# First cross attention: a key tile one step earlier, the output projection in step 0, the context's statistics a sequence at a time

## The chip, the cores and the metric

The kernel runs on one core of a Trainium2 chip. The metric is the device time of one execution in microseconds (us). A core has five engines that run side by side and meet only at semaphores: TensorE (PE; its weight loads are PEld), VectorE (DVE), ScalarE (ACT), GpSimd (POOL) and SyncE (SP, which issues transfers).

## The reference

A decoder of two layers works on x, 8 sequences of 112 rows and 256 columns. Its parts follow each other: self attention with rotary positions, cross attention, a mixture of Kronecker experts, a second self attention, a second cross attention, and a last block with its own mixture of experts. The change touches the first cross attention alone, 16 heads of 64:

```
def _L0_xattn_ref(x, latents, mask, ...):      # x: the context, 8 x 375 rows; latents: the normed stream
    xn, ln = layernorm(x), layernorm(latents)
    q  = ln @ Wq
    kv = concat([xn @ Wkv, ln @ Wkv], axis=1)  # 375 + 112 = 487 keys and values
    qn, kn = rmsnorm(q, qn_g) * scale, rmsnorm(k, kn_g)
    attn = softmax(where(mask, qn @ kn^T, -max))
    return (attn @ v) @ Wout + bout            # the caller adds it to the stream
```

## The kernel before

A phase of the kernel is a set of five instruction lists, one an engine, written out in full. TensorE's results go through the 8 banks of PSUM as a ring: the n-th tile of the list takes bank n modulo 8, and waits until that bank's last tile has been read out (`Ring`, `step_tiles`). The order in `step_tiles` must be TensorE's order.

The first cross attention is cut into sections. The build section (`FIRST`) makes keys, values and query of sequence 0. Section 0, sections 1 to 6 (`MIDDLE`) and section 7 run the heads of one sequence each, and all but the last also build the next sequence beside it; sections from 1 on add the output of the sequence before to the stream (`tail`). Every section has 10 steps (`ALL`). Steps 0 to 7 take two heads each: scores (L960), then on VectorE the mask and row minimum (L855), on ScalarE the exponential (L759), on VectorE the division (L819), then TensorE turns the weights (L1000) one step later, ScalarE and VectorE copy one head each out of PSUM (L777, L882), and in steps 3, 5, 7 and 9 four heads at a time are multiplied by the values (L990); VectorE keeps the result in `oT` (L825).

What is built are five tiles, m = 0 to 4: keys and values of the 112 latent rows (0), the query (1), and three chunks of 125 context rows (2, 3, 4). A tile is normed by VectorE (`normalise`, L810), turned by TensorE (table `TURN`), scaled on its way out of PSUM by ScalarE (L751), and multiplied by the weights: `KEY` gives the step of its key product, `VALUE` that of its value product (L940, four matmuls each; a float32 matmul shows as two records). A key product has a chain behind it: ScalarE squares it (L783), VectorE copies it to `kn` and sums the squares (L893, L896, L900), GpSimd takes the inverse root (L719), VectorE multiplies (L871, in the step after `KEY`, ahead of that step's copies and divisions), TensorE turns it back (table `BACK`), ScalarE copies it to `kT` (L769). VectorE and GpSimd run their lists strictly in order, so a wait in one step holds all that is listed behind it.

In step 1 of sections 1 to 7, TensorE projects the last sequence's output (L974, 8 matmuls) and VectorE adds bias and stream and takes the next norm's statistics (L906 on). Tile 4's x is turned in step 6, its keys are made in step 7, its values come in step 8 and its keys are turned back in step 9, between the two halves of the last value product. The build section also takes the mean and variance of all 21 context chunks of sequences 1 to 7: three in each of steps 1 to 7 (L844), then 21 aggregations (L915), and section 0 begins only when GpSimd has the inverse deviations (L730).

Of the kernel before, what the change touches and what calls it, by code (L numbers as in the profile page):

```python
# [26 lines left out]
ALU = mybir.AluOpType  # L27
# [3 lines left out]
B, T, D = 8, 112, 256  # L31
C = 375
CT = 125
# [3 lines left out]
EPS = 1e-5  # L37
# [150 lines left out]
BEFORE = {"rope": 0, "cross": B, "kron": 2 * B, "scaled": 3 * B, "mha": 4 * B}  # L188
# [405 lines left out]
def phase_cross_attention_normed(nc, env, ahead):  # L594
    ctx = ExitStack()
    with ctx:
        sb, sem = tools(nc, ctx, "cross")
        DH, NT = 64, C // CT
# [3 lines left out]
        wq, wkv, wo, bo, rows_in, mask_in = (ahead[n] for n in ("w_q", "w_kv", "w_out", "b_out", "ctx", "mask"))  # L602
        qk_gamma = sb("qk_gamma", [128, 1])
        stats = sb("stats", [128, B * NT, 6])
# [25 lines left out]
        s_divided, s_oT, s_more = sem("divided"), sem("oT"), sem("more_stats")  # L630
        HALVES = [slice(0, DH), slice(DH, 128)]
        KEY_CHUNKS = [slice(c * CT, c * CT + (CT if c < NT else T)) for c in range(NT + 1)]
        MORE = (B - 1) * NT

# [4 lines left out]
        TURNED = [0, 2, 3, 4]  # L641


        TURN = {0: [0], 2: [2], 3: [3], 6: [4]}
        BACK = {3: 0, 5: 1, 6: 2, 8: 3, 9: 4}
        KEY = {0: 0, 2: 1, 3: 2, 5: 3, 7: 4}
        VALUE = {1: 0, 4: 2, 6: 3, 8: 4}
        ALL = STEPS + 2

        def step_tiles(i, s, heads_too, build, tail):  # L650

            names = []
            if heads_too:
                names += [("S", i, 2 * s), ("S", i, 2 * s + 1)] * (s < STEPS)
            if build:
                names += [("xT", i, c) for c in TURN.get(s, [])]
            if tail:
                names += [("out", i)] * (s == 1)

            back = [("kT", i, BACK[s], j) for j in range(2) if build and s in BACK]  # L660
            names += back * (s < ALL - 1)
            if heads_too:
                names += [("O", i, (s - 3) // 2)] * (s >= 3 and s % 2 == 1)
            names += back * (s == ALL - 1)
            if heads_too:
                names += [("PT", i, 2 * s - 2), ("PT", i, 2 * s - 1)] * (1 <= s <= STEPS)
            if build:
                names += [("mm", i, KEY[s], j) for j in range(2) if s in KEY]
                names += [("mm", i, VALUE[s], j) for j in range(2, 4) if s in VALUE]
            return names  # L670
# [14 lines left out]
        def count(seq, each, k):  # L685


            t, offset = seq
            return t * (2 * each) + (offset * each + k + 1)
# [17 lines left out]
        @block.gpsimd  # L707
        def _(pool):

            inverse_roots(pool, env, BEFORE["cross"] + B - 1, slice(B - 1, B))  # L710
            for i in range(2):
                pool.memset(bias[i][:, C:KEYS], 0.0).then_inc(set_up, 1)

            def section(ring, turn, i, seq, heads_too, build, tail):
                for m in range(TILES * build):

                    n = height[m]
                    pool.wait_ge(s_mean, count(after(seq, 1), TILES, m))
                    pool.tensor_tensor(ssq[0:n, m, 1, :], ssq[0:n, m, 0, :], env.minus_half[0:n, 0:H],  # L719
                                       ALU.pow).then_inc(s_rms, 1)  # L720
                    if tail and m == 0:
                        b = seq[0] * 2 + seq[1] - 1
                        inverse_roots(pool, env, BEFORE["kron"] + b, slice(b, b + 1))
                if tail and heads_too and not build:
                    b = seq[0] * 2 + seq[1] - 1
                    inverse_roots(pool, env, BEFORE["kron"] + b, slice(b, b + 1))
                if build and not heads_too:

                    pool.wait_ge(s_var, 1)
                    pool.tensor_tensor(mv[0:CT, NT:B * NT, 3], mv[0:CT, NT:B * NT, 2],  # L730
                                       env.minus_half[0:CT, 0:(B - 1) * NT], ALU.pow).then_inc(s_rstd, 1)

            program_of(pool, section)

        def turned(m, seq):
# [60 lines left out]
        def _(dve):  # L796
# [37 lines left out]
            def section(ring, turn, i, seq, heads_too, build, tail):  # L834
# [3 lines left out]

                    normalise(0, following)
                for s in range(ALL):  # L840
                    if not heads_too and build and 1 <= s < B:

                        for k in range(NT * s, NT * s + NT):
                            dve.bn_stats(stats[0:CT, k, :], rows_in[:, k, :]).then_inc(s_more, 1)  # L844
                    if heads_too and s < STEPS:
                        if s == 0:
                            dve.wait_ge(s_bias, count(seq, 1, 0))
                        for u in (2 * s, 2 * s + 1):
                            src = ring.wait_full(dve, ("S", i, u), turn)

                        dve.tensor_copy(waited[:, s:s + 1], src[0:1, 0:1])
                        for u in (2 * s, 2 * s + 1):

                            src = ring.bank(("S", i, u))
                            dve.tensor_tensor_reduce(out=P[u % 4][:], in0=src[0:T, 0:KEYS], in1=bias[par][:],  # L855
                                                     scale=1.0, scalar=BIG, op0=ALU.add, op1=ALU.min,
                                                     accum_out=low[:, u:u + 1])\
                                .then_inc(ring.free(("S", i, u)), 1)
                    for m in TURN.get(s + 1, []) * build:

                        if m >= 3:
                            ring.wait_full(dve, ("xT", i, TURNED[TURNED.index(m) - 2]), turn)
                        normalise(m, following)
                    if build and s - 1 in KEY:
                        m = KEY[s - 1]
# [18 lines left out]
                        divide(seq, s)  # L884
                    if heads_too and s >= 3 and s % 2 == 1:
                        keep(ring, turn, i, seq, (s - 3) // 2)
                    if build and s in KEY:
                        m = KEY[s]
                        n = height[m]
                        for j in range(2):  # L890
# [8 lines left out]

                        dve.tensor_scalar(ssq[0:n, m, 0, :], ssq[0:n, m, 0, :], 1.0 / DH, 1e-16, ALU.mult, ALU.max)\  # L900
                            .then_inc(s_mean, 1)
                    if tail and s == 1:
                        b = seq[0] * 2 + (seq[1] - 1)
                        xb = env.x[:, bass.ds(b, 1), :].rearrange("p a d -> p (a d)")
                        src = ring.wait_full(dve, ("out", i), turn)
                        dve.tensor_tensor(res[:], bo[:], src[0:T, 0:D], ALU.add).then_inc(ring.free(("out", i)), 1)  # L906
                        ring.wait_read(dve, ("out", i), turn)
                        dve.tensor_tensor(xb, xb, res[:], ALU.add).then_inc(s_res, 1)
                        if b < B - 1:
                            dve.wait_ge(s_res, b + 1)  # L910
                            take_statistics(dve, env, BEFORE["kron"] + b, b, 1.0, EPS)
                if build and not heads_too:
                    dve.wait_ge(s_more, MORE)
                    for k in range(NT, B * NT):
                        last = dve.bn_aggr(mv[0:CT, k, 0:2], stats[0:CT, k, :])  # L915
                    last.then_inc(s_more, 1)
                    dve.wait_ge(s_more, MORE + 1)
                    dve.tensor_scalar(mv[0:CT, NT:B * NT, 2], mv[0:CT, NT:B * NT, 1], EPS, None, ALU.add)\
                        .then_inc(s_var, 1)
                    dve.wait_ge(s_rstd, 1)  # L920
                    dve.wait_ge(set_up, 2)


            normalise(0, (0, 0))
            take_statistics(dve, env, BEFORE["cross"] + B - 1, B - 1, 1.0 + EPS, EPS * EPS)
# [4 lines left out]
        def _(pe):  # L930
# [21 lines left out]
            def section(ring, turn, i, seq, heads_too, build, tail):  # L952
                par = seq[1] % 2
                following = after(seq, 1)
                for s in range(ALL):
# [8 lines left out]
                    for m in TURN.get(s, []) * build:  # L964
# [1 line left out]
                        pe.wait_ge(s_xn, count(following, len(TURNED), TURNED.index(m)))  # L966
                        transposes(pe, env, out, xn[TURNED.index(m) % 2], height[m], 128, KC)\
                            .then_inc(ring.full(("xT", i, m)), 1)
                    if tail and s == 1:

                        out = ring.wait_free(pe, ("out", i), turn)
                        pe.wait_ge(s_oT, count(after(seq, -1), 1, 0))
                        for k in range(8):
                            last = pe.matmul(out[0:T, 0:D], oT[:, k, :], wo[:, k, :], start=k == 0, stop=k == 7)  # L974
                        last.then_inc(ring.full(("out", i)), 1)
                    if build and s in BACK and s < ALL - 1:
                        turn_back(ring, turn, i, following, BACK[s])
                    if heads_too and s >= 3 and s % 2 == 1:
                        w = (s - 3) // 2
                        out = ring.wait_free(pe, ("O", i, w), turn)  # L980
                        for j in range(2):
                            if build and s == ALL - 1 and j == 1:
                                turn_back(ring, turn, i, following, BACK[s])
                            for a in range(2):
                                ring.wait_read(pe, ("PT", i, 4 * w + 2 * j + a), turn)
                            for c in range(NT + 1):
# [21 lines left out]
                        multiply(ring, turn, i, following, m, (0, 1))  # L1008
                    if build and s in VALUE:
                        multiply(ring, turn, i, following, VALUE[s], (2, 3))  # L1010
                if build and not heads_too:
                    turn_back(ring, turn, i, following, TILES - 1)
                if build:

                    ring.wait_read(pe, ("kT", i, TILES - 1, 1), turn)

            program_of(pe, section)
# [1840 lines left out]
```

## Time and profile before

| | us |
|---|---|
| three runs | 1314.81, 1326.12, 1325.95 (median 1325.95) |
| the profiled execution | 1317.5 |
| its span in the trace | 1315.7 |
| busy in the span: PE / DVE / ACT / POOL | 1144.4 / 850.5 / 607.7 / 267.6 |

The first cross attention reaches from about 198 to 744 us in the span. A timeline line has the start, the duration and the instruction; in square brackets stands the idle time of the engine before it and what ended that. Ends of matmuls are modelled and overlap the next by about 0.1 us, so distances between starts are safer than sums of durations. The granted clock is 1.00 when TensorE has its full 2.4 GHz and 0.50 at 1.2 GHz.

### The profile page before, as it was taken

What the parts mean: (1) busy time and instruction counts of PE and PEld (TensorE: products, weight loads), DVE (VectorE), ACT (ScalarE), POOL (GpSimd) and SP (SyncE); (2) the same over time, 40 slices, a digit from 0 to 9 for tenths busy, and PEclk for the clock granted to TensorE, in tenths of its full rate; (3) what the DMA queues carried; (4) which work ended last, traced back from release to release, by engine and by line L of the source; (5) the groups of instructions that cost most, each with busy time, mean ns of one, the idle gap of its engine ahead of it and who ended that gap; (6) DMA issues with size and microseconds to landing.
All of it is one profiled execution on the core that took longest, in us unless ns stands there. A gap on an engine that the chain in (4) does not pass through costs nothing. (4 is left out here: it accounts for less than half of the span.)

```text
span 1315.7 us, 27802 instructions
## 1 busy us (share of the span) xinstructions
PE 1144.4 (87%) x10990; PEld 808.9 (61%) x10990; DVE 850.5 (65%) x2188; ACT 607.7 (46%) x1838; POOL 267.6 (20%) x316
## 2 busy tenths in 40 slices
PE   6999988799999999999999798886987877697692
PEld 3566653466666666656566688885665655466692
DVE  4766646576767676767677468336877888655225
ACT  2454534354545454545454464223657778532000
POOL 2313213321212121212121100003021122302303
PEclk9999989899999999999999889875798999697796
DMA  6700000000000000000000321001320000192212
GB/s 209 196 1 1 1 1 1 1 1 1 1 1 1 1 1 1 1 1 1 1 1 1 143 83 67 2 3 36 101 83 25 1 2 1 33 373 84 91 48 63
DMA packets 32523, 54.86 MB, mean 42 GB/s; under 512 B 3247, under 2 KB 27308, under 8 KB 31388
## 3 DMA queue, kind: packets, MB, share of 16 engines
q1 hardware_dynamic: 30700, 50.34, 11.4%
q0 software_dynamic: 768, 1.84, 0.5%
q8 instruction: 89, 1.46, 0.5%
q10 hardware_dynamic: 928, 0.92, 0.2%
q14 instruction: 38, 0.31, 0.1%
HBM read 48.50 MB, written 4.59 MB: 40 GB/s over the span
## 5 line engine op out<-in xcount | busy, mean ns | idle before, releaser
L719 POOL TENSOR_TENSOR cross_rms<-cross_rms,minus_half 125x16 f32<-125x16 f32 (+1 forms) x40 | 116.0, 2901 | 346.9 <-DVE cross_rms L900 346.9
L940 PE MATMUL psum<-cross_w_kv,cross_xT 128*125 128x512 f32 x384 | 172.9, 594 | 0.0
L759 ACT ACTIVATE cross_P<-cross_P,cross_row_min 112x487 f32<-112x487 f32 x128 | 88.5, 693 | 109.2 <-DVE cross_row_min L855 109.2
L940 PEld LDWEIGHTS psum<-cross_w_kv,cross_xT 128*125 128x125 f32 x384 | 68.5, 188 | 70.5 <-issue 70.5
L871 DVE TENSOR_TENSOR cross_kn<-cross_kn,cross_rms 125x512 f32<-125x512 f32 (+1 forms) x80 | 51.7, 688 | 79.0 <-POOL cross_rms L719 79.0
L492 PE MATMUL psum<-rope_w_qkv,rope_xT 128*112 128x512 f32 x192 | 91.8, 615 | 4.9 <-DMA rope_w_qkv<-in_L_attn_w_qkv 2.7
L1898 ACT ACTIVATE over_P<-psum,over_minus_max 125x112 f32<-125x112 f32 x256 | 86.2, 371 | 0.0
L960 PEld LDWEIGHTS psum<-cross_kT,cross_qT 64*112 64x112 f32 x1024 | 59.5, 175 | 41.3 <-issue 38.6
L893 DVE COPY cross_kn<-psum 125x512 f32<-125x512 f32 (+1 forms) x80 | 54.2, 688 | 40.6 <-ACT cross_squares L783 40.6
L855 DVE CUSTOM_DVE_ANT_0 cross_P<-psum,cross_mask_bias 112x487 f32<-112x487 f32 x128 | 79.5, 656 | 0.3 <-issue 0.3
L783 ACT ACTIVATE cross_squares<-psum 125x512 f32<-125x512 f32 (+1 forms) x80 | 47.9, 598 | 63.6 <-PE psum L940 63.6
L960 PE MATMUL psum<-cross_kT,cross_qT 64*112 64x125 f32 (+1 forms) x1024 | 70.8, 277 | 1.4 <-DVE cross_whole L832 0.8
L1000 PE MATMUL psum<-ident,cross_P 112*125 112x112 f32 (+1 forms) x512 | 67.5, 275 | 4.5 <-DVE cross_P L819 4.5
L1947 DVE TENSOR_REDUCE over_max<-psum 125x4 f32<-125x448 f32 x96 | 55.2, 616 | 18.9 <-PE psum L2082 18.8
L940 PE MATMUL psum<-cross_w_kv,cross_lT 128*112 128x512 f32 x128 | 59.6, 611 | 7.0 <-ACT cross_lT L751 7.0
L1000 PEld LDWEIGHTS psum<-ident,cross_P 112*125 112x125 f32 (+1 forms) x512 | 56.9, 177 | 10.2 <-issue 5.3
L990 PE MATMUL psum<-cross_PT,cross_v 125*64 125x112 f32 (+1 forms) x1024 | 60.4, 267 | 1.8 <-ACT cross_PT L777 1.5
L313 POOL TENSOR_TENSOR rope_qk<-rope_qk,rope_rot 112x512 f32<-112x512 f32 x32 | 40.6, 1270 | 97.8 <-DVE rope_rot L404 97.7
L990 PEld LDWEIGHTS psum<-cross_PT,cross_v 125*64 125x64 f32 (+1 forms) x1024 | 50.7, 138 | 12.6 <-issue 6.5
L1898 ACT ACTIVATION_READ_ACCUMULATOR over_P<-psum,over_minus_max 125x1 f32 x256 | 57.9, 226 | 0.0
L492 PEld LDWEIGHTS psum<-rope_w_qkv,rope_xT 128*112 128x112 f32 x192 | 32.4, 182 | 41.5 <-issue 33.8
L819 DVE TENSOR_SCALAR cross_P<-cross_P,cross_recip 112x487 f32<-112x487 f32 x128 | 54.8, 470 | 2.3
(310 smaller groups left out, 2436.9 us busy)
## 6 DMA issues: line engine op xcount, KB each, us to landing
moe_w<-in_w SPq DMA_DIRECT2D x10, 1024.0 KB, 12.4
moe_more_w<-in_w SPq DMA_DIRECT2D x6, 1024.0 KB, 13.2
rope_w_qkv<-in_L_attn_w_qkv SPq DMA_DIRECT2D x3, 1024.0 KB, 10.7
cross_ctx<-in_ctx SPq DMA_DIRECT2D x1, 3000.0 KB
over_ctx<-in_ctx SPq DMA_DIRECT2D x1, 3000.0 KB
cross_w_kv<-in_L_xattn_Wkv SPq DMA_DIRECT2D x1, 2048.0 KB
kron_b_up_then_router<-in_B_up SPq DMA_DIRECT2D x1, 2048.0 KB, 7.8
kron_a_up_then_a_down<-in_A_up SPq DMA_DIRECT2D x1, 2048.0 KB, 13.4
```

Source lines behind the costliest of these rows:

```text
L492: last = pe.matmul(out[0:T, :], xT[n % 2][:, k, :], wq[:, k, j * 512:(j + 1) * 512], start=k == 0, stop=k == KC - 1)
L719: pool.tensor_tensor(ssq[0:n, m, 1, :], ssq[0:n, m, 0, :], env.minus_half[0:n, 0:H], ALU.pow).then_inc(s_rms, 1)
L759: act.activation(P[u % 4][:], P[u % 4][:], ACT.Exp, bias=low[:, u:u + 1], scale=-1.0, accum_out=sums[:, u:u + 1]).then_inc(s_exp, 1)
L819: dve.tensor_scalar(P[u % 4][:], P[u % 4][:], rs[:, u:u + 1], None, ALU.mult)\
L855: dve.tensor_tensor_reduce(out=P[u % 4][:], in0=src[0:T, 0:KEYS], in1=bias[par][:], scale=1.0, scalar=BIG, op0=ALU.add, op1=ALU.min, accum ...
L893: dve.tensor_copy(kn[m % 2][0:n, j * 512:(j + 1) * 512], ring.bank(("mm", i, m, j))[0:n, :])\
L940: last = pe.matmul(out[0:n, :], turned(m, seq)[:, k, 0:n], w[:, k, j * 512:(j + 1) * 512], start=k == 0, stop=k == KC - 1)
L960: last = pe.matmul(out[a][0:T, keys], qT[par][rows, s, :], kT[par][rows, s, keys], start=True, stop=True)
L990: last = pe.matmul(out[rows, j * T:(j + 1) * T], v[par][0:n, c, u, :], PT[u % 4][0:n, c * T:(c + 1) * T], start=c == 0, stop=c == NT)
L1000: last = pe.transpose(out[0:n, c * T:(c + 1) * T], P[u % 4][:, c * CT:c * CT + n], env.ident[0:T, 0:T])
L1898: last = act.activation(p[:, i * T:(i + 1) * T], src[0:CT, i * T:(i + 1) * T], ACT.Exp, bias=low[:, at, r, i:i + 1], scale=DH ** -0.5, acc ...
L1947: dve.tensor_reduce(mx[:, slot(b, c), r, :], heads(src[0:CT, 0:4 * T], 4, T), AX.X, ALU.max)\
```

## The change

The tables move tile 4's turn from step 6 to 5, its keys from 7 to 6 (ahead of tile 3's values, which move to 7), and the turns back of tiles 3 and 4 from 8 and 9 to 7 and 8. The projection and its addition move from step 1 to step 0; on TensorE it stands behind the turn of tile 0's x and ahead of tile 0's keys, on VectorE ahead of the block that copies those keys. The context's statistics are now taken for one sequence in each section that builds: one chunk in each of steps 1, 2, 3, the aggregation in step 4, the inverse deviation on GpSimd behind tile 2's inverse norm; the next section waits for them in step 1, ahead of tile 2's norm.

```diff
-        TURN = {0: [0], 2: [2], 3: [3], 6: [4]}
-        BACK = {3: 0, 5: 1, 6: 2, 8: 3, 9: 4}
-        KEY = {0: 0, 2: 1, 3: 2, 5: 3, 7: 4}
-        VALUE = {1: 0, 4: 2, 6: 3, 8: 4}
+        TURN = {0: [0], 2: [2], 3: [3], 5: [4]}
+        BACK = {3: 0, 5: 1, 6: 2, 7: 3, 8: 4}
+        KEY = {0: 0, 2: 1, 3: 2, 5: 3, 6: 4}
+        VALUE = {1: 0, 4: 2, 7: 3, 8: 4}
...
             if tail:
-                names += [("out", i)] * (s == 1)
+                names += [("out", i)] * (s == 0)
...
# GpSimd, behind tile m's inverse norm
+                    c = seq[0] * 2 + seq[1] + 2
+                    if m == 2 and c < B:
+                        rows = slice(c * NT, c * NT + NT)
+                        pool.wait_ge(s_var, 0 + c)
+                        pool.tensor_tensor(mv[0:CT, rows, 3], mv[0:CT, rows, 2], env.minus_half[0:CT, 0:NT], ALU.pow)\
+                            .then_inc(s_rstd, 1)
...
# VectorE, at the head of a step
-                    if not heads_too and build and 1 <= s < B:
-                        for k in range(NT * s, NT * s + NT):
-                            dve.bn_stats(stats[0:CT, k, :], rows_in[:, k, :]).then_inc(s_more, 1)
+                    c = seq[0] * 2 + seq[1] + 2
+                    if build and c < B and 1 <= s <= NT:
+                        k = c * NT + s - 1
+                        dve.bn_stats(stats[0:CT, k, :], rows_in[:, k, :]).then_inc(s_more, 1)
+                    if build and c < B and s == NT + 1:
+                        dve.wait_ge(s_more, (c - 1) * (NT + 1) + NT)
+                        for k in range(c * NT, c * NT + NT):
+                            last = dve.bn_aggr(mv[0:CT, k, 0:2], stats[0:CT, k, :])
+                        last.then_inc(s_more, 1)
...
+                        if m == 2 and heads_too:
+                            dve.wait_ge(s_rstd, 0 + following[0] * 2 + following[1])
...
# VectorE: the block of the tail stands ahead of "if build and s in KEY", which moves behind it
-                    if tail and s == 1:
+                    if tail and s == 0:
...
# TensorE
-                    if tail and s == 1:
+                    if tail and s == 0:
                         out = ring.wait_free(pe, ("out", i), turn)
...
-                    if build and s in BACK and s < ALL - 1:
+                    if build and s in BACK:
                         turn_back(ring, turn, i, following, BACK[s])
...
-                            if build and s == ALL - 1 and j == 1:
-                                turn_back(ring, turn, i, following, BACK[s])
```

Gone with them are the 21 aggregations, the one inverse deviation and the waits at the end of the build section.

## Rows read from the trace of the kernel before

**Rows 1.** stretches of one core: engine busy us (instructions), then granted clock, DMA share, GB/s
```profile
377.80:442.80 65.00, 63.59 (x460) 40.56 (x456) 46.20 (x117) 33.33 (x76) 15.06 (x6) 1.00 0.00 1
```

**Rows 2.** timeline of TensorE, head of a middle section: start, us, instruction, idle before
```profile
377.85 1.10 PE L960 MATMUL psum<-cross_kT,cross_qT 64*112 64x125 f32 x16
379.00 0.38 PE L181 MATMUL psum<-ident,cross_xn 112*128 112x112 f32 x2
380.25 3.69 PE L940 MATMUL psum<-cross_w_kv,cross_lT 128*112 128x512 f32 x8 [0.87 <-ACT cross_lT L751]
383.87 1.10 PE L960 MATMUL psum<-cross_kT,cross_qT 64*112 64x125 f32 x16
384.90 3.71 PE L974 MATMUL psum<-cross_w_out,cross_oT 128*112 128x256 f32 x16
```

**Rows 3.** timeline of TensorE, last steps of a middle section
```profile
361.97 1.09 PE L960 MATMUL psum<-cross_kT,cross_qT 64*112 64x125 f32 x16
...
369.07 1.02 PE L181 MATMUL psum<-ident,cross_kn 125*128 125x125 f32 x8
369.92 1.00 PE L1000 MATMUL psum<-ident,cross_P 112*125 112x112 f32 x8
370.76 3.61 PE L940 MATMUL psum<-cross_w_kv,cross_xT 128*125 128x512 f32 x8
...
375.78 1.22 PE L181 MATMUL psum<-ident,cross_kn 125*128 125x125 f32 x8 [0.49 <-DVE cross_kn L871]
```

**Rows 4.** timeline of TensorE, head of section 0, which projects nothing out
```profile
254.84 1.10 PE L960 MATMUL psum<-cross_kT,cross_qT 64*112 64x125 f32 x16
...
263.17 1.07 PE L1000 MATMUL psum<-ident,cross_P 112*125 112x112 f32 x8 [1.38 <-DVE cross_P L819]
```

**Rows 5.** timeline of VectorE, two key tiles in consecutive steps of a middle section
```profile
339.18 1.29 DVE L871 TENSOR_TENSOR cross_kn<-cross_kn,cross_rms 112x512 f32<-112x512 f32 x2 [1.78 <-POOL cross_rms L719]
...
342.19 1.28 DVE L893 COPY cross_kn<-psum 125x512 f32<-125x512 f32 x2
...
347.81 1.29 DVE L871 TENSOR_TENSOR cross_kn<-cross_kn,cross_rms 125x512 f32<-125x512 f32 x2 [1.77 <-POOL cross_rms L719]
...
350.01 0.86 DVE L819 TENSOR_SCALAR cross_P<-cross_P,cross_recip 112x487 f32<-112x487 f32 x2
```

**Rows 6.** timeline of GpSimd: one tile's inverse norms; the context's 21 inverse deviations
```profile
344.88 2.90 POOL L719 TENSOR_TENSOR cross_rms<-cross_rms,minus_half 125x16 f32<-125x16 f32 x1 [5.74 <-DVE cross_rms L900]
...
243.92 3.71 POOL L730 TENSOR_TENSOR cross_mean_var<-cross_mean_var,minus_half 125x21 f32<-125x21 f32 x1 [3.03 <-DVE cross_mean_var L918]
```

**Rows 7.** timeline of TensorE, first scores of section 1, and section 7
```profile
312.88 1.10 PE L960 MATMUL psum<-cross_kT,cross_qT 64*112 64x125 f32 x16 [0.77 <-DVE cross_whole L832]
...
715.48 0.99 PE L990 MATMUL psum<-cross_PT,cross_v 125*64 125x112 f32 x16 [1.53 <-ACT cross_PT L777]
```

**Rows 8.** timeline of TensorE, from the build section into section 0
```profile
227.09 0.40 PE L181 MATMUL psum<-ident,cross_xn 125*128 125x125 f32 x2 [2.98 <-DVE cross_xn L810]
...
241.76 1.51 PE L181 MATMUL psum<-ident,cross_kn 125*128 125x125 f32 x8 [2.25 <-DVE cross_kn L871]
...
248.23 0.61 PE L181 MATMUL psum<-ident,cross_xn 112*128 112x112 f32 x2 [2.32 <-DVE cross_xn L810]
249.71 5.20 PE L940 MATMUL psum<-cross_w_kv,cross_lT 128*112 128x512 f32 x8 [0.87 <-ACT cross_lT L751]
```

**Rows 9.** timeline of VectorE, the context's statistics in the build section
```profile
225.56 1.07 DVE L844 BATCH_NORM_STATS2 cross_stats<-cross_ctx 125x6 f32<-125x256 f32 x3
...
242.14 1.49 DVE L915 BATCH_NORM_AGGREGATE cross_mean_var<-cross_stats 125x2 f32<-125x6 f32 x21
```

**Rows 10.** stretches as in rows 1, around the start of section 0
```profile
224.00:227.00 3.00, 0.12 (x1) 0.00 (x0) 2.91 (x8) 0.60 (x1) 0.06 (x1) 1.00 0.00 0
...
242.80:252.90 10.10, 6.24 (x25) 3.45 (x24) 3.66 (x23) 2.92 (x8) 3.71 (x1) 0.51 0.00 1
...
262.00:270.00 8.00, 6.83 (x46) 4.32 (x48) 6.80 (x17) 4.52 (x11) 0.00 (x0) 1.00 0.00 0
```

More of the change, by code:

```diff
@@ L632, in phase_cross_attention_normed @@
         KEY_CHUNKS = [slice(c * CT, c * CT + (CT if c < NT else T)) for c in range(NT + 1)]
-        MORE = (B - 1) * NT
         TILES = 5
@@ L657, in step_tiles @@
             if tail:
-                names += [("out", i)] * (s == 1)
-            back = [("kT", i, BACK[s], j) for j in range(2) if build and s in BACK]
-            names += back * (s < ALL - 1)
+                names += [("out", i)] * (s == 0)
+            if build:
+                names += [("kT", i, BACK[s], j) for j in range(2) if s in BACK]
             if heads_too:
                 names += [("O", i, (s - 3) // 2)] * (s >= 3 and s % 2 == 1)
-            names += back * (s == ALL - 1)
             if heads_too:
@@ L726, in section @@
                     inverse_roots(pool, env, BEFORE["kron"] + b, slice(b, b + 1))
[L727 to L731, printed above, removed]
             program_of(pool, section)
@@ L840, in section @@
                 for s in range(ALL):
-                    if not heads_too and build and 1 <= s < B:
-                        for k in range(NT * s, NT * s + NT):
-                            dve.bn_stats(stats[0:CT, k, :], rows_in[:, k, :]).then_inc(s_more, 1)
+                    c = seq[0] * 2 + seq[1] + 2
[7 more added lines that the diff above has]
+                        last.then_inc(s_more, 1)
+                        dve.wait_ge(s_more, c * (NT + 1))
+                        dve.tensor_scalar(mv[0:CT, c * NT:c * NT + NT, 2], mv[0:CT, c * NT:c * NT + NT, 1], EPS, None,
+                                          ALU.add).then_inc(s_var, 1)
                     if heads_too and s < STEPS:
                         if s == 0:
+                            dve.wait_ge(set_up, 2)
                             dve.wait_ge(s_bias, count(seq, 1, 0))
@@ L886, in section @@
                         keep(ring, turn, i, seq, (s - 3) // 2)
+                    if tail and s == 0:
+                        b = seq[0] * 2 + (seq[1] - 1)
+                        xb = env.x[:, bass.ds(b, 1), :].rearrange("p a d -> p (a d)")
+                        src = ring.wait_full(dve, ("out", i), turn)
+                        dve.tensor_tensor(res[:], bo[:], src[0:T, 0:D], ALU.add).then_inc(ring.free(("out", i)), 1)
+                        ring.wait_read(dve, ("out", i), turn)
+                        dve.tensor_tensor(xb, xb, res[:], ALU.add).then_inc(s_res, 1)
+                        if b < B - 1:
+                            dve.wait_ge(s_res, b + 1)
+                            take_statistics(dve, env, BEFORE["kron"] + b, b, 1.0, EPS)
                     if build and s in KEY:
@@ L901, in section @@
                             .then_inc(s_mean, 1)
-                    if tail and s == 1:
[L903 to L921, printed above, removed]
             normalise(0, (0, 0))
@@ L1010, in section @@
                         multiply(ring, turn, i, following, VALUE[s], (2, 3))
-                if build and not heads_too:
-                    turn_back(ring, turn, i, following, TILES - 1)
                 if build:
```

## The prediction, made before the changed kernel ran

> **What bounds the kernel now.** I read the stretches by section first, then TensorE's timeline inside a section, then those of the engines that it waits for. Sections 1 to 6 each last 65.0 us and TensorE is busy for 63.6 of them at the full clock, VectorE for 46 [rows 1]: TensorE sets the pace, and what a section can gain is TensorE's 1.4 us of waiting. The reader is to see where these are: 0.87 us in step 0 for tile 0's scaled x [rows 2], and 0.49 us in step 9 for tile 4's normed keys [rows 3]. The rest of the kernel's 1317.5 us isn't touched.
>
> **One chain does the explaining.** After a key product, TensorE gets the normed keys 375.78 - 369.07 = 6.7 us later [rows 3]; VectorE's multiplication begins some 0.8 us earlier, about 5.9 after the product (an estimate: half of the pair's 1.29 [rows 5] and a handover of 0.15). VectorE waits there for GpSimd, whose power takes 2.90 [rows 6], and all that it has listed behind waits too: the copy of a turned head, then the two divisions that release the next turn of weights.
>
> **Part 1: the projection in step 0.** Its 3.71 us [rows 2] now stand where TensorE waited 0.87, so that wait goes; what it needs, the last copy to `oT`, comes before tile 0's norm in VectorE's list, and TensorE turned that at 379.00 without trouble [rows 2]. But in step 1 the projection covered something. Section 0 has no projection and shows the head without it: the second turn of weights starts 263.17 - 254.84 = 8.3 us after tile 0's keys, having waited 1.38 us for the divisions behind the multiplication [rows 4]. TensorE's work between is two scores of 1.03 (383.87 to 384.90), one turn of 0.84 and one product of 3.6, the turn of x 0.3 [rows 2, 3]: 6.8 us, so 1.5 is lost. With the wait for x gone, 1.5 - 0.87 = +0.65 us a section, six times: **+3.9**. VectorE's addition in step 0 fits before tile 0's first squares are ready; nothing else moves with it, and no queue of transfers is passed.
>
> **Part 2: tile 4's keys one step after tile 3's.** The 0.49 goes, and so do the ragged ends of the split value product (transposes of 1.22 instead of the 0.85 between 369.07 and 369.92) [rows 3]: -0.85. What is late next: two key tiles now follow each other, and rows 5 show how that goes, since tiles 1 and 2 do so already in steps 2 and 3: multiplication at 339.18, copies of the next tile only at 342.19, its multiplication at 347.81, its divisions until 350.01 + 0.86 = 350.87 [rows 5]. In steps 2 to 5 scores and a value product of heads lie between and hide it. In steps 6 to 8 less does. Count from the end of tile 3's keys: multiplication at 5.9; tile 4's copies 3.0 behind it, less the 0.3 of a copy to `oT` that step 6 lacks; tile 4's multiplication 5.6 behind those, at 14.2; divisions done 3.06 later, less the mask's 0.3, at 17.0; the bank of the second head's turn is free after one more copy to `oT`, at about 17.5. TensorE comes there much earlier: step 6 takes 1.03 + 0.85 + 0.84 + 3.6 = 6.3; step 7 is the 7.1 of before (361.97 to 369.07) and 0.85 for tile 3's transposes [rows 3]; with tile 4's transposes and the first head's turn that is 6.3 + 7.95 + 0.85 + 0.4 = 15.5. I take 1.8 us of waiting (the estimates in it leave 1.4 to 2.2), net **+0.95** a section, seven times with section 0: **+6.6**.
>
> **Part 3: banks.** Before section 1 TensorE waits 0.77 us for the last bank of `oT` [rows 7], since there the ring starts anew. The product now is the last tile of a section, not third from last. By the order of names the second scores of sections 3, 5 and 7 then fall on its bank, and section 1's don't: -0.8 + 3 x 0.77 = **+1.5**. Section 7 has little to fill its waits (1.53 for one copy [rows 7]); VectorE's addition ahead of its second scores adds about 0.2 more.
>
> **Part 4: statistics.** Three in a step cost 1.07 us and 21 aggregations 1.49 [rows 9]: 0.36 and 0.07 each. A section's share, 1.1 + 0.2 and a sum, stands on VectorE in steps 1 to 4, each time ahead of a multiplication that waits 1.78 or 1.77 for GpSimd [rows 5]: I cost it at nothing; without that cover it would be 1.5 us a section. GpSimd's power over 3 columns is about 0.9 by the slope between 2.90 for 16 and 3.71 for 21 [rows 6]; it waits for VectorE's step 4 with tile 3's norm queued behind it, which isn't due before step 5's product. The norm that waits for it is a section away.
>
> **Part 5: build section.** Section 0's first turn waited 2.32 us for the 21 deviations, tile 4's x 2.98 behind step 5's statistics, its keys 2.25 [rows 8], 7.55 in all. These become three waits of about 2.2 (tile 4's x, now behind step 3's multiplication; tiles 3 and 4's keys: 6.7 of chain less 0.85 + 3.6 of work), so -0.9; 0.7 less of statistics ahead of two norms. From 242.8 to 252.9 the granted clock was 0.51 on average [rows 10], and section 0's first product took 5.20 instead of 3.69 [rows 8, 2]; beside it two sets of transposes lost 0.29 and 0.23 (1.51 for 1.22, 0.61 for 0.38) and the first scores, 1.10 at the full clock, some 0.9. With the clock kept, -2.9: together **-4.5**. If it falls again at the new waits, only -1.6.
>
> **The sum:** 3.9 + 6.6 + 1.5 + 0.2 - 4.5 = +7.7 us on the profiled 1317.5, 1325.2. The median of the runs lies 8.45 above the profiled execution, and one run of the three 2.7 below it; on the median it would be 1333.7. A new set of runs can fall on either level: I say **1329**, which is no change that a measurement can tell (it takes about 1%, 13 us).
>
> **Rivals.** *A, the waits don't come:* the divisions are ready in time, and each section sheds 0.87 + 0.85 = 1.7. 6 x -1.7, -0.85 for section 0, then +1.7 and -4.5 as above: -13.9, 1303.6, or 1312 on the median. Section 0's wait of 1.38 and the spacing in rows 5 speak against it. Chance 0.12.
> *B, only the head waits:* tile 4's chain starts early enough, because squares and copies of step 6 don't queue as in step 3: +3.9 - 7 x 0.85 + 1.7 - 4.5 = -4.9, 1312.6 or 1321. VectorE's order is written out, so I give 0.13.
> *C, the clock falls in the new waits, slower:* the place is steps 7 and 8, where TensorE would now wait about 1.8 in 3.5 us in every section, as it had waited 2.25 at 239.5 before the fall at 242.8 [rows 8, 10]. That fall lasted 10.1 us at half speed; among dense work it costs 5 us. In seven sections: +35 on the sum, 1360 to 1369; it decides against the kernel by 1% as soon as two sections fall. For it: that fall. Against: the wait of 2.98 us up to 227.09 passed at clock 1.00, and so did the 1.38 at 263 [rows 10, 4]. Chance 0.12.
> The Trainium skill has a rule for this, in "TensorE: Matmul & The Clock Gate", section "HAM oscillation": a loop that leaves TensorE idle once in every tile can be throttled again in every tile. By that rule C's 1360 would hold. The trace agrees only in part, since of the waits just named two passed without a fall.
>
> **How the numbers follow.** The forecast has 0.63: 1316 to 1344 (1325 and 1334, each with 1.4 to 2.2 for the wait of part 2, -1.6 instead of -4.5, and the lower run). To that come most of B and the edges of A and C. Range 1313 to 1346. Faster by over 1% needs the better half of A: 0.07. Slower by over 1% is C and the forecast's worst end: 0.20. Within 1%: 0.73.
>
> **What would show it.** In the profile after: sections 1 to 6 last 66.5 us (65.0 or less is A or B); in each, a wait of 1.4 us for the divided weights in step 2 and, in step 8, waits for `kn`, divided weights and the copy to `oT` that sum to 1.8; none for tile 0's x; 0.8 us before the scores of sections 3, 5 and 7; section 0's first product at about 3.7 us. A granted clock under 1.00 inside a section is C. If VectorE's statistics end a wait of TensorE, part 4 is wrong.

## The result, and the profile after

The changed kernel takes 1330.01 us (median of 20 runs, 1321.5 to 1341.64), the kernel before 1319.55 (median of 20 runs, 1313.78 to 1328.27). The ratio is 1.0069, with a 95% interval of 1.0039 to 1.0100: about 9 us slower, inside the 1% that was called no change, and on the side that was forecast. The ratio leaves out the changed kernel's slowest run, 1341.64, which lies over 1.5% above its fastest one. Even the lower end of the interval is above 1, so the kernel is slower, by a little. The sum had said +7.7.

The two profiled executions differ by less, 1320.7 us of span against 1315.7. Cut at the same instructions on TensorE, the differences are (after minus before, us):

| stretch | before | after | difference | forecast |
|---|---|---|---|---|
| before tile 0's first turn (not touched) | 198.39 | 196.11 | -2.3 | 0 |
| build, to the end of section 0's first product | 56.45 | 53.16 | -3.3 | -4.5 |
| rest of section 0, to section 1's first scores | 58.04 | 58.48 | +0.4 | +0.2 |
| sections 1 to 6, to section 7's first scores | 390.26 | 403.39 | +13.1 | +11.9 |
| section 7, to the last projection | 33.97 | 35.85 | +1.9 | +0.2 |
| last projection, to the next phase's router | 10.68 | 8.81 | -1.9 | 0 |
| the rest of the kernel (not touched) | 567.9 | 564.9 | -3.0 | 0 |

From tile 0's first turn to the router the phase grew from 549.4 to 559.7 us, +10.3. The last projection gained only from the clock: the same 16 matmul records took 5.55 us at a granted 0.67 before and 3.68 at 1.00 after. The two untouched stretches happened to be 5.3 us shorter together in this execution, so single spans of this kernel say little about 1%.

A middle section of the changed kernel (stretch and length, then busy us of TensorE, its weight loads, VectorE, ScalarE and GpSimd with the number of instructions, then the granted clock), as in [rows 1]:

```profile
307.75:374.60 66.85, 64.03 (x458) 40.50 (x456) 47.38 (x124) 33.01 (x76) 15.84 (x7) 1.00 0.00 1
```

It lasts 66.85 us instead of 65.0 at the same full clock; VectorE has 1.2 us more to do and TensorE waits 2.8 instead of 1.4. TensorE's timeline says where. First the head of a section, answering to [rows 2]:

```profile
375.76 0.38 PE L181 MATMUL psum<-ident,cross_xn 112*128 112x112 f32 x2
375.98 3.62 PE L970 MATMUL psum<-cross_w_out,cross_oT 128*112 128x256 f32 x16
379.44 3.60 PE L937 MATMUL psum<-cross_w_kv,cross_lT 128*112 128x512 f32 x8
...
391.30 1.07 PE L994 MATMUL psum<-ident,cross_P 112*125 112x112 f32 x8 [1.38 <-DVE cross_P L816]
```

The projection starts without a wait behind the turn of x, and tile 0's product has lost its 0.87. The second turn of weights now waits 1.38 us for the divisions: section 0's wait [rows 4], to the hundredth. (The bracket understates the cost of a wait, since the modelled end of the matmul before it comes late; the distances between starts are used below where a cost is counted.) Then the second half of a section, answering to [rows 3]:

```profile
345.44 1.76 PE L984 MATMUL psum<-cross_PT,cross_v 125*64 125x112 f32 x32 [0.51 <-DVE cross_PT L890]
...
348.06 3.61 PE L937 MATMUL psum<-cross_w_kv,cross_xT 128*125 128x512 f32 x8
351.60 1.09 PE L957 MATMUL psum<-cross_kT,cross_qT 64*112 64x125 f32 x16
...
362.57 3.61 PE L937 MATMUL psum<-cross_w_kv,cross_xT 128*125 128x512 f32 x8
366.56 1.22 PE L181 MATMUL psum<-ident,cross_kn 125*128 125x125 f32 x8 [0.38 <-DVE cross_kn L879]
368.27 1.27 PE L994 MATMUL psum<-ident,cross_P 112*125 112x112 f32 x8 [0.50 <-DVE cross_P L816]
369.37 3.61 PE L937 MATMUL psum<-cross_w_kv,cross_xT 128*125 128x512 f32 x8
372.91 1.76 PE L984 MATMUL psum<-cross_PT,cross_v 125*64 125x112 f32 x32
```

Step 8 waits twice, for tile 4's normed keys and for the divided weights; between the starts of the two products lie 6.80 us, of which 3.54 (the product, from its start to the next) and 1.69 (two turns, 369.07 to 370.76 in [rows 3]) are work, so 1.6 in all (1.8 was the forecast). The 0.51 before step 5's value product was not forecast. VectorE's timeline of the same steps, answering to [rows 5], shows the chain:

```profile
357.38 1.29 DVE L879 TENSOR_TENSOR cross_kn<-cross_kn,cross_rms 125x512 f32<-125x512 f32 x2 [1.78 <-POOL cross_rms L716]
...
360.08 1.28 DVE L911 COPY cross_kn<-psum 125x512 f32<-125x512 f32 x2
...
365.72 1.29 DVE L879 TENSOR_TENSOR cross_kn<-cross_kn,cross_rms 125x512 f32<-125x512 f32 x2 [1.78 <-POOL cross_rms L716]
...
367.65 0.86 DVE L816 TENSOR_SCALAR cross_P<-cross_P,cross_recip 112x487 f32<-112x487 f32 x2
```

Twice VectorE stands still for GpSimd with the divisions behind it: 8.34 us from one multiplication to the next, as tiles 1 and 2 had it less one copy to `oT` (8.63 [rows 5]). Counted from the end of tile 3's keys at 351.60, the first multiplication comes at 5.8, the copies at 8.5, the second multiplication at 14.1, and the divisions are done at 16.9; the prediction had 5.9, 8.6, 14.2 and 17.0. The ring's wait came where the names said, before sections 3, 5 and 7, and section 7 has a wait of its own:

```profile
442.29 1.10 PE L957 MATMUL psum<-cross_kT,cross_qT 64*112 64x125 f32 x16 [0.77 <-DVE cross_whole L829]
...
720.70 1.07 PE L994 MATMUL psum<-ident,cross_P 112*125 112x112 f32 x8 [1.74 <-DVE cross_P L816]
```

And the build section, answering to [rows 8]:

```profile
219.05 0.41 PE L181 MATMUL psum<-ident,cross_xn 125*128 125x125 f32 x2 [2.07 <-DVE cross_xn L807]
...
220.06 5.31 PE L937 MATMUL psum<-cross_w_kv,cross_xT 128*125 128x512 f32 x8
...
231.91 1.22 PE L181 MATMUL psum<-ident,cross_kn 125*128 125x125 f32 x8 [2.25 <-DVE cross_kn L879]
...
238.75 1.22 PE L181 MATMUL psum<-ident,cross_kn 125*128 125x125 f32 x8 [2.19 <-DVE cross_kn L879]
...
245.65 3.69 PE L937 MATMUL psum<-cross_w_kv,cross_lT 128*112 128x512 f32 x8 [0.87 <-ACT cross_lT L748]
```

Three waits of 2.07 to 2.25, as worked out, and section 0's first product at the full clock. But the clock fell earlier instead: behind the first of these waits a product that takes 3.6 at the full clock took 5.31, in stretches granted 0.77 and 0.60:

```profile
218.00:222.00 4.00, 2.95 (x13) 1.93 (x14) 1.70 (x8) 1.85 (x4) 3.71 (x2) 0.77 0.00 0
222.00:224.00 2.00, 2.00 (x4) 0.72 (x3) 0.73 (x2) 0.39 (x1) 0.00 (x0) 0.60 0.00 0
```

### The profile page after: what moved, and what is told of

Its sections match the earlier page's. It is cut to its first block and busy times, and to the rows that moved or that the text cites. A ratio compares the mean times of both kernels' runs of the same rounds, so it can differ in the third digit from the quotient of the medians.

```text
span 1320.7 us, 27821 instructions
## 1 busy us (share of the span) xinstructions
PE 1139.2 (86%) x10990; PEld 802.7 (61%) x10990; DVE 851.3 (64%) x2194; ACT 606.7 (46%) x1838; POOL 269.5 (20%) x322
## 5 line engine op out<-in xcount | busy, mean ns | idle before, releaser
L994 PE MATMUL psum<-ident,cross_P 112*125 112x112 f32 (+1 forms) x512 | 71.0, 280 | 17.4 <-DVE cross_P L816 17.4
```

What stands on the lines that cost most here:

```text
L994: last = pe.transpose(out[0:n, c * T:(c + 1) * T], P[u % 4][:, c * CT:c * CT + n], env.ident[0:T, 0:T])
```

## The experiments

The theory: VectorE isn't short of time (47.4 us busy in a section of 66.85), it has its work in a bad order. It holds two divisions behind a multiplication that waits for GpSimd; in the kernel before TensorE had other work where this would show, and the change moved that work (the projection) and put two such multiplications close together (the tables). The rival: VectorE has too much to do since the statistics were spread over the sections. "Phase" is the time from tile 0's first turn to the router in the profiled execution, 549.4 us before and 559.7 after the change; ratios are to the kernel before.

**The projection back in step 1**

```diff
-                names += [("out", i)] * (s == 0)
+                names += [("out", i)] * (s == 1)
...
# VectorE's addition and TensorE's projection, the same edit in both lists
-                    if tail and s == 0:
+                    if tail and s == 1:
```

> The changed kernel with the projection and its addition back in step 1; all else as changed. Theory (the order of VectorE's list: divisions stand behind a multiplication that waits for GpSimd, and the projection covered this in step 1): the wait of 1.38 us for divided weights in step 2 goes and the 0.87 us for tile 0's x comes back, so a middle section falls from 66.85 to about 66.3 us and the kernel by about 3 us; the waits in steps 5 and 8 stay. Rival (VectorE is late because of the statistics added to it): the wait in step 2 stays at 1.38 and a section grows by 0.87 to about 67.7.

Ratio 1.0043 (0.9999 to 1.0086); phase 555.5, 4.2 below the changed kernel. Sections last 66.35 us, and 67.05 where the ring of banks starts anew behind them. TensorE's waits in one of the latter:

```profile
378.28 3.69 PE L937 MATMUL psum<-cross_w_kv,cross_lT 128*112 128x512 f32 x8 [0.87 <-ACT cross_lT L748]
413.06 1.76 PE L984 MATMUL psum<-cross_PT,cross_v 125*64 125x112 f32 x32 [0.51 <-DVE cross_PT L890]
434.17 1.22 PE L181 MATMUL psum<-ident,cross_kn 125*128 125x125 f32 x8 [0.37 <-DVE cross_kn L879]
435.88 1.27 PE L994 MATMUL psum<-ident,cross_P 112*125 112x112 f32 x8 [0.50 <-DVE cross_P L816]
443.05 1.10 PE L957 MATMUL psum<-cross_kT,cross_qT 64*112 64x125 f32 x16 [0.76 <-DVE cross_whole L829]
```

0.87 is back, 1.38 is gone, though VectorE has the same statistics to take. The projection had been a cover; the change took 0.87 off in one step and paid 1.38 two steps on. Section 7 has its old waits again too, 1.53 in place of 1.74, and lasts 34.34 us instead of 35.85.

**The tables of before**

```diff
-        TURN = {0: [0], 2: [2], 3: [3], 5: [4]}
+        TURN = {0: [0], 2: [2], 3: [3], 6: [4]}
...
-        KEY = {0: 0, 2: 1, 3: 2, 5: 3, 6: 4}
+        KEY = {0: 0, 2: 1, 3: 2, 5: 3, 7: 4}
...
```

> The changed kernel with the four tables of before (tile 4 turned in step 6, its keys in 7, turned back in 9); projection in step 0 and statistics as changed. Theory: the waits in step 8 (0.37 and 0.50, and 0.25 for the bank) and the 0.51 in step 5 go, 0.49 in step 9 comes back, 1.38 in step 2 stays; a middle section 65.5 us; the 0.77 before sections 3, 5, 7 goes and comes back before section 1; kernel some 10 us below the changed one, 0.3 to 0.5% under the kernel before. Rival (statistics on VectorE cause the waits): the 0.51 in step 5 stays, sections above 66 us.

Ratio 1.0016 (0.9975 to 1.0058); phase 548.9, 10.8 below the changed kernel. Sections last 65.57 us, with two waits left:

```profile
391.67 1.07 PE L997 MATMUL psum<-ident,cross_P 112*125 112x112 f32 x8 [1.38 <-DVE cross_P L817]
438.48 1.22 PE L181 MATMUL psum<-ident,cross_kn 125*128 125x125 f32 x8 [0.49 <-DVE cross_kn L880]
```

All that the tables brought is gone from steps 5 and 8. The gain over the kernel before, which the expectation put at 0.3 to 0.5%, isn't in the runs: their interval leaves room for 0.25% at most.

**The statistics alone** (the two edits above together)

> The kernel before with the statistics alone moved, one sequence a section. Theory: middle sections stay at 65.0 us with the old waits of 0.87 and 0.49, and the build section with section 0's first product is 4 to 5 us shorter: 0.3 to 0.4% faster than before. Rival (statistics cost VectorE time that TensorE waits for): sections of 65.5 to 66.5 us, no gain or slower.

Ratio 1.0004 (0.9964 to 1.0043); phase 546.9, 2.5 below the kernel before. Sections last 65.07 us with their old waits, so the statistics cost a section nothing. The forecast gain of 4 to 5 us came out at 2.5 in the profile and can't be seen in the runs: tile 4's x still waited 2.01 us and the keys 2.25, and behind each the clock fell (two products back to back took 8.48 us instead of 7.04, and section 0's first one 5.20 as before).

**The statistics back in the build section**, all else as changed

```diff
# VectorE; the aggregations, the inverse deviations on GpSimd and their waits go back with it
-                    if build and c < B and 1 <= s <= NT:
-                        k = c * NT + s - 1
-                        dve.bn_stats(stats[0:CT, k, :], rows_in[:, k, :]).then_inc(s_more, 1)
+                    if not heads_too and build and 1 <= s < B:
+                        for k in range(NT * s, NT * s + NT):
+                            dve.bn_stats(stats[0:CT, k, :], rows_in[:, k, :]).then_inc(s_more, 1)
...
```

> The changed kernel with the context's statistics taken in the build section as before, all 21 chunks; tables and projection as changed. Theory (statistics cost nothing beside GpSimd's work): middle sections keep their 66.85 us and their waits in steps 2, 5 and 8; the build section up to section 0's first x is 2 to 5 us longer, the kernel the same or up to 0.4% slower than the changed one. Rival: with VectorE relieved, the waits in steps 2 and 5 fall and sections go below 66.5 us.

Ratio 1.0054 (1.0018 to 1.0090); phase 563.3, 3.6 above the changed kernel in the profile, which the runs don't show (1.0054 against 1.0069). Sections stay at 66.86 us and all the waits stay, those of step 8 (0.37 and 0.50) too:

```profile
398.73 1.07 PE L991 MATMUL psum<-ident,cross_P 112*125 112x112 f32 x8 [1.38 <-DVE cross_P L814]
419.73 1.76 PE L981 MATMUL psum<-cross_PT,cross_v 125*64 125x112 f32 x32 [0.51 <-DVE cross_PT L876]
```

VectorE was busy for 46.13 us a section instead of 47.38, and no wait moved: the rival falls.

**Tile 4's x turned behind step 5's value product**

```diff
+                    late = build and heads_too and s == 5
-                    for m in TURN.get(s, []) * build:
+                    for m in TURN.get(s, []) * (build and not late):
...
                         last.then_inc(ring.full(("O", i, w)), 1)
+                    for m in TURN.get(s, []) * late:
...
```

> The changed kernel, in step 5 of the sections with heads tile 4's x turned behind the product by the values instead of ahead of it; nothing else. Theory (the earlier turn of tile 4's x adds one name to step 5 and so puts the value product on the bank of the head that VectorE copies last): the wait of 0.51 us in step 5 shrinks to 0.2 or less, a middle section from 66.85 to 66.4 to 66.6 us, the kernel by 2 to 3 us. Rival (the statistics in step 4 make that copy late): the wait stays at 0.5.

Ratio 1.0008 (0.9974 to 1.0042); phase 556.5, 3.2 below the changed kernel. Sections last 66.35 us and step 5 has no wait any more. So the 0.51 came from the ring. By the order of names, with one more ahead of it in step 5, the value product falls on the bank of head 7's turned weights, which VectorE copies last, and has to wait for that copy before its first matmul, not only before its last ones; without it, it falls on the bank of head 6, which ScalarE copies, as in the kernel before.

**VectorE's multiplication behind its divisions**

```diff
-                    if build and s - 1 in KEY:
-                        m = KEY[s - 1]
-                        ...
                     if heads_too and 1 <= s <= STEPS:
                         u = 2 * s - 1
                         ...
                     if heads_too and s < STEPS:
                         divide(seq, s)
                     if heads_too and s >= 3 and s % 2 == 1:
                         keep(ring, turn, i, seq, (s - 3) // 2)
+                    if build and s - 1 in KEY:
+                        m = KEY[s - 1]
+                        ...
```

> The changed kernel with VectorE's multiplication of the keys moved in its step from ahead of the copy and the divisions to behind them; nothing else. Theory: the divisions no longer wait for GpSimd, so the waits in steps 2 (1.38), 5 (0.51) and 8 (1.1) all go and a middle section is about 63.7 us, 3.1 under the changed kernel; seven sections give about 20 us, some 1310 us, 0.7 to 1% faster than the kernel before. Rival (TensorE waits because VectorE has too much to do): the waits move but sections stay above 66 us, since VectorE's work is the same.

Ratio 0.9865 (0.9784 to 0.9946); phase 529.7, 30.0 below the changed kernel, half as much again as forecast; by the ratios it is 2.0%, about 27 us. Section 0 and sections 1 to 6 are each some 3.85 us shorter, 27.0 together; the other 3 us lie in the build section and from section 7 on, where the clock fell at other places. The expectation had added up bracketed idle times; by the distances between starts the waits of steps 2, 5 and 8 had cost 1.61, 0.57 and 1.66 us. A section of this kernel:

```profile
304.35:367.34 62.99, 62.93 (x457) 40.50 (x457) 47.52 (x124) 32.86 (x76) 15.97 (x7) 1.00 0.01 1
```

VectorE is busy for the same 47.5 us as in the changed kernel, and TensorE waits for nothing. Of the waits in sections 0 to 6, section 0's first one of 0.87 apart, only those of the ring are left. The multiplication no longer holds the divisions, and its own result still comes before TensorE wants it.

**The same order in the kernel before**

> The kernel before with VectorE's multiplication of the keys behind the copy and the divisions of its step; tables, projection and statistics as before. Theory (in the kernel before nothing in a middle section waits for the divisions, since projection and value products cover them): middle sections stay at 65.0 us with the waits 0.87 and 0.49; only section 0 loses its wait of 1.38 in step 2; the kernel 0.1% faster, no change that can be measured. Rival (the order on VectorE costs by itself, and the changed kernel with it was faster for that alone): sections of 63.5 to 64 us and the kernel 0.5 to 1% faster.

The edit is the same, on the tables, projection and statistics of before. Ratio 0.9962 (0.9927 to 0.9997); phase 548.4, 1.0 below the kernel before. Sections last 64.95 us and keep both waits:

```profile
373.57 1.22 PE L181 MATMUL psum<-ident,cross_kn 125*128 125x125 f32 x8 [0.48 <-DVE cross_kn L885]
378.04 3.69 PE L940 MATMUL psum<-cross_w_kv,cross_lT 128*112 128x512 f32 x8 [0.87 <-ACT cross_lT L751]
```

Section 0 has lost its 1.38 and is 1.85 us shorter, the middle sections together 0.55; the build section, where the clock fell more often than before, took 2.9 more. That is the 0.1 to 0.2% of the theory; the runs say 0.4%, with an interval that ends just short of no change, and why they say more stays open. So the order alone is worth 0.1 to 0.4%, the change alone costs 9 us, and both together gain 18 (1.35%, with an interval of 0.5 to 2.2%).

**The change, VectorE's divisions first, and one ring for the six middle sections** (on top of the edit that puts the multiplication behind the divisions)

```diff
-        rings = [..., ring_of([MIDDLE, MIDDLE], PAIRS - 1),
+        rings = [..., ring_of([MIDDLE] * (B - 2), 1),
...
-                section(rings[2], t, 0, (t, 1), *MIDDLE)
-                section(rings[2], t, 1, (t, 2), *MIDDLE)
+                section(rings[2], 0, 2 * t, (t, 1), *MIDDLE)
+                section(rings[2], 0, 2 * t + 1, (t, 2), *MIDDLE)
```

> The changed kernel with the multiplication behind the divisions, and the six middle sections in one ring of banks instead of three turns of a ring of two sections. Theory: the three waits of 0.77 us before sections 3, 5 and 7 go, every middle section is 63.0 us, the kernel about 2 us below the one with two-section rings, 1.3 to 1.5% faster than before.

Ratio 0.9778 (0.9736 to 0.9819), 1296.57 us: the fastest of all. Every middle section lasts 62.99 us and in sections 1 to 6 the profile lists no wait of TensorE at all:

```profile
370.56:433.55 62.99, 62.93 (x456) 40.49 (x457) 47.51 (x124) 32.88 (x76) 15.98 (x7) 1.00 0.00 1
```

The three waits of 0.77 are gone as forecast; from section 1's first turn of x to section 6's, over two of them, that is 314.95 us instead of 316.41. The phase as a whole is 0.6 us shorter, since the build section was 1.7 longer this time. The runs gained more than that over the kernel with three turns, but the two intervals overlap, with six runs each, taken on two chips: only the 1.5 us over two of the waits are shown.

## Why the prediction was right, and where it wasn't

The side, the size and the mechanism held: two waits that the change makes, each from VectorE's order, outweigh the two that it removes. That 1329 and 1330.01 lie so near each other is partly luck: 1329 was chosen between two levels of the kernel before, and its runs came to 1319.55, from which the sum gives 1327.3. In the phase the sum gave +7.7 and the profiles +10.3; four stretches came out higher than forecast, and the last projection's 1.9, which was the clock and in no term, took part of that back. By its parts:

- **Part 1** (projection): +0.65 a section forecast. To the end of the query's product a section took 20.61 us before and 21.13 after: +0.52. The wait is the 1.38 of section 0; the first experiment takes it away. Against a section without either wait (19.51, divisions first), the wait for x had cost 1.1 and the one for the divisions costs 1.6, where the sum had 0.87 and 1.5.
- **Part 2** (tables): +0.95 a section forecast; the rest of a section grew from 44.45 to 45.73, +1.28. The chain behaved as counted from [rows 5], with 1.6 us of waiting instead of 1.8. The remainder is the wait of step 5, 0.51 in its bracket and 0.57 by starts. This is what the prediction missed: it went through the ring for the last product of a section, not for the tile that moved into step 5.
- **Part 3** (ring): right in place and size, three times 0.77. Section 7 was mis-sized: 0.2 forecast, 1.9 measured. With the addition on VectorE (715.91 to 717.65) ahead of the mask of its second scores, there is one wait of 1.74 for the divisions where before there had been one of 1.53 later [rows 7]; with projection and addition back in step 1 the old waits return. Behind the 1.74 the clock fell for a while (0.79 and 0.73 up to 727.0; the scores at 721.70 took 1.76 instead of 1.10).
- **Part 4** (statistics): nothing in a section, as costed, shown by leaving them out and by moving them alone. GpSimd's power over three columns took 0.85 us; the slope quoted gives 0.8, where the prediction wrote 0.9.
- **Part 5** (build section): -4.5 forecast with the clock kept, -1.6 if it fell again; it fell, in another place and for a shorter time, and the stretch gained 3.3.

Rival A's time was reached, and passed, by two edits that the change doesn't contain. Rival B fell with the 1.6 us of step 8. Rival C fell: every stretch inside sections 0 to 6 shows a clock of 1.00 with 2.8 us of waiting in each. The rule of the Trainium skill that stood behind it ("TensorE: Matmul & The Clock Gate", section "HAM oscillation") agrees with this trace only in the build section, where one wait of three was followed by a fall; in the middle sections none was.

## What to carry to other kernels

On an engine that runs its list in order, what is ready goes ahead of what waits: here the same instructions in another order were worth 2% of the kernel, more than any move between steps, though only 0.1 to 0.4% before the moves had taken the cover away. Before work is moved into a gap, look at what it was covering where it stood; a section that lacks it, as section 0 did, shows the price. And a ring of banks couples a moved tile with all the tiles behind it: count the ring anew, name by name, up to the place where it closes.

## What the runs showed of the hardware

Whether the granted clock falls behind a wait couldn't be told from the wait's length. One of 2.98 us passed at 1.00 in the kernel before [rows 8, 10]. The changed kernel and the one with the divisions first have the same waits of 2.07 and then 2.25 on TensorE in their build sections: in the first, the 2.07 was followed by a fall and the 2.25 passed, and in the second it was the other way round:

```profile
220.05 0.40 PE L181 MATMUL psum<-ident,cross_xn 125*128 125x125 f32 x2 [2.07 <-DVE cross_xn L807]
...
221.06 3.61 PE L937 MATMUL psum<-cross_w_kv,cross_xT 128*125 128x512 f32 x8
...
231.21 1.65 PE L181 MATMUL psum<-ident,cross_kn 125*128 125x125 f32 x8 [2.25 <-DVE cross_kn L893]
232.65 4.90 PE L937 MATMUL psum<-cross_w_kv,cross_xT 128*125 128x512 f32 x8
```

Up to section 0's first turn of x the first took 48.26 us and the second 46.55, since behind the second's slow product the next wait was 0.50 instead of 2.19. So where the clock falls moves the phase by some 1.7 us from one profile to the next.
